# A rewritten prologue for a quaternion memory layer in front of a six-layer transformer

**Trace summary.** How to read it: one execution, slowest core, us unless ns; L and a number is a source line. 1 busy time by engine, 2 the same in 40 slices (tenths; PEclk the granted TensorE clock), 3 DMA queues, 4 the chain that set the end, 5 groups by cost and what they waited for, 6 DMA issues and landing times.

```text
span 500.9 us, 12080 instructions; the slowest of 8 cores (496.9 to 500.9 us)
## 1 busy us (share of the span) xinstructions
PE 425.3 (85%) x4595; PEld 339.0 (68%) x4595; DVE 373.2 (75%) x818; ACT 332.3 (66%) x595; POOL 319.9 (64%) x234
## 2 busy tenths in 40 slices
PE   2656953679999999899899998999998999999684
PEld 2444852467777778678677777777777787787563
DVE  4589864667878878878878878878878788788332
ACT  2450012267789789789788778788887897887642
POOL 1066520767696687796787887966977966765300
PEclk9875755689999999999999999999999999999885
DMA  7950002625155155354253652463461741341300
GB/s 178 273 208 1 0 10 97 193 50 128 45 127 147 66 127 142 117 127 126 87 128 99 198 128 84 97 187 133 96 163 50 171 127 45 86 127 43 85 1 16
DMA packets 24776, 54.02 MB, mean 108 GB/s; under 512 B 2800, under 2 KB 6896, under 8 KB 24720
## 3 DMA queue, kind: packets, MB, share of 16 engines
q1 hardware_dynamic: 24720, 53.26, 39.5%
HBM read 42.43 MB, written 10.81 MB: 106 GB/s over the span
## 4 chain that ended last, share of the span: by engine, by line
PE 45%; POOL 21%; issue 13%; DVE 12%; ACT 5%; DMA 2%; SPq 1%; POOLq 0%; DVEq 0%
PE ps L730 9%; PE ps L725 9%; POOL u L364 8%; POOL u L377 5%; PE ps L776 5%; PE ps L838 5%; PE ps L818 5%; PE ps L875 4%; POOL sq L370 3%; PE ps L884 2%; DMA tr<-in_x 2%; POOL tabl L355 2%; ACT pr L530 2%; POOL frs L382 1%; POOL fdiag L387 1%
## 5 line engine op out<-in xcount | busy, mean ns | idle before, releaser
L1120 DVE TENSOR_TENSOR tr<-ps,tabl 128x1024 f32<-128x1024 f32 x80 | 96.2, 1221 | 40.2 <-ACT sq L500 40.1
L377 POOL TENSOR_TENSOR u<-u,rn 128x1024 f32<-128x1024 f32 x40 | 75.3, 1904 | 71.9 <-DVE rn L966 71.9
L364 POOL TENSOR_TENSOR u<-tr 128x512 f32<-128x512 f32 x80 | 100.9, 1278 | 21.8 <-DVE tr L1120 21.8
L500 ACT ACTIVATE sq<-ps 128x512 f32<-128x512 f32 x80 | 47.9, 599 | 50.5 <-PE ps L725 48.3
L725 PE MATMUL ps<-whi,xs 128*128 128x512 f32 x240 | 78.8, 411 | 0.0
L725 PE MATMUL ps<-wlo,xs 128*128 128x512 f32 x120 | 57.9, 483 | 8.0 <-DVE xs L1109 7.3
L725 PEld LDWEIGHTS ps<-whi,xs 128*128 128x128 f32 x240 | 48.0, 200 | 6.9
L526 ACT ACT_TABLE_LOAD x40 | 51.3, 1283 | 0.7
L370 POOL TENSOR_TENSOR sq<-sq 128x1024 f32<-128x1024 f32 x20 | 47.5, 2377 | 2.9 <-ACT sq L500 2.9
L522 ACT ACTIVATE kT<-ps 64x512 f32<-64x512 f32 x80 | 47.2, 590 | 2.3 <-PE ps L730 0.8
L349 POOL TENSOR_TENSOR wlo<-wraw,whi 128x1024 fp32r<-128x1024 f32 x18 | 42.8, 2380 | 4.8 <-DVE u L1044 4.8
(11 more groups left out here) (173 smaller groups left out, 850.8 us busy)
## 6 DMA issues: line engine op xcount, KB each, us to landing
vf<-v_scratch SPq DMA_DIRECT2D x80, 256.0 KB, 5.0
v_scratch<-vs SPq DMA_DIRECT2D x20, 512.0 KB, 2.7
wraw<-in_wqkv SPq DMA_DIRECT2D x18, 512.0 KB, 7.7
wo<-in_wo SPq DMA_DIRECT2D x6, 512.0 KB, 8.1
w<-in_w SPq DMA_DIRECT2D x6, 341.0 KB, 8.6
vf<-in_w SPq DMA_DIRECT2D x5, 341.0 KB, 9.5
w<-in_w SPq DMA_DIRECT2D x6, 192.0 KB, 8.5
tr<-in_x SPq DMA_DIRECT2D x3, 256.0 KB, 10.7
```

What stands on the lines that cost most here:

```text
L364: pool.tensor_tensor(uh[:, j, :, :, lo], th[:, j, :, 0, :, lo], th[:, j, :, 1, :, hi], ALU.add).then_inc(added, 1)
L377: pool.tensor_tensor(x, x, rn[:, g % 2, j * H:(j + 1) * H].unsqueeze(2).broadcast_to([P, H, DH]), ALU.mult).then_inc((q_normed, k_normed)[ ...
L500: act.activation(sq[:, c * 512:c * 512 + 512], ps[:, QK_BANK[c], :], ACT.Square).then_inc(squared, 1)
L1120: v.tensor_tensor(tr[:, c, :, :].rearrange("p s (h d) -> p s h d", d=DH), q, cs, ALU.mult).then_inc(rotated, 1)
```

**Starting point.**

- time of the kernel, median of 3 runs: 502.68 us (501.24 to 503.02)
- the profiled execution: 502.67 us
- span of the profiled core (the slowest of 8, 496.9 to 500.9): 500.9 us
- busy: TensorE, VectorE, ScalarE, GpSimd: 425.3, 373.2, 332.3, 319.9 us
- of these in the first 84 us: 46.04, 58.61, 21.11, 28.21 us

**Computes.**

```python
keys   = (h @ Wk.T + bk) as 32 quaternions;  keys /= max(norm(keys), 1e-12)
values = (h @ Wv.T + bv) as 32 quaternions
memory = cumsum(quat_mul(values, keys), over tokens)
r      = quat_mul(memory, quat_conj(keys)) / sqrt(position)
x1     = x + gate_a * (layernorm(r) * g + b) @ Wo.T + gate_a * bo
```

**Change tried.** Results and mathematics stay, up to rounding. Changed are the order and the form of the prologue:

- **Loads.** The identity comes alone ahead of x; the other constants, the bias rows and the quaternion masks come later. W1 of layers 2 to 5 is loaded when the prefix product is done, into od and pT instead of vf; layer 1's small weights come earlier.
- **Layer norms.** 1/sqrt is one power on GpSimd (`deviations`) instead of eight VectorE instructions. Group 1 has factors of its own.
- **Key norms.** `unit_keys` works on group 0, group 1, and groups 2 and 3 together. Its sums and one temporary lie in PSUM (bank 7), the other two in SBUF.
- **Quaternion product with the conjugate keys.** ScalarE writes a 4x4 matrix per key (`factors`, seven copies); VectorE multiplies it with the memory in PSUM and sums over four, in two halves. The division by sqrt(position) is gone: the layer norm's epsilon is multiplied by the position (C_EPS).
- **Output.** Gate, g and centring are folded into the output weights (`wo_c`), and x + gated bias + gated h is made ahead (`base_done`). The raw product r goes through `wo_c` and is scaled per token as it is added.
- **GpSimd.** kT and vf are cleared at the start, the weights are split ahead of the tables.
- **Feed-forward biases.** The 36 products stand behind `project(0, 5)` and `project(1, 5)` in the loop, 18 each.
- **First tile.** Tile 0 of xT is made first, one half of its rows by ScalarE and the other by VectorE.

The core of the diff, with eight columns of indentation taken off:

```diff
+ky, kw = (vs[:, 0, 256 * j:256 * j + 256] for j in range(2))
+wo_ga, diag_ga, b_rows, wo_g = (vs[:, 1, P * j:P * j + P] for j in range(4))
+wo_c, bo_ga = fsq[:, :], fdiag[0:1, :]
...
+retr, retrT = (pr[:, :, :].rearrange("p h n -> p (h n)")[:, 512 * j:512 * j + 512] for j in range(2))
...
+w1_early = [w1[0][:, :], w1[1][:, :]] + [od[:, 2 * DI * j:2 * DI * j + 2 * DI] for j in range(3)] + [pT[:, :, :].rearrange("p k n -> p (k n)")[:, 0:2 * DI]]
...
-    sp.dma_start(cst[:, :], cst_d).then_inc(in_cst, 16)
+    sp.dma_start(cst[:, C_ID:C_ID + P], cst_d[:, C_ID:C_ID + P]).then_inc(in_ident, 16)
...
-    sp.dma_start(wkv, wkv_d).then_inc(in_wkv, 16)
...
-            sp.dma_start(row[:, :], row_d.partition_broadcast(P)).then_inc(in_row, 16)
+            sp.dma_start(wkv, wkv_d).then_inc(in_wkv, 16)
+    sp.dma_start(cst[:, C_TRI:C_END], cst_d[:, C_TRI:C_END]).then_inc(in_cst, 16)
+    sp.dma_start(row[:, :], row_d.partition_broadcast(P)).then_inc(in_row, 16)
...
-    sp.dma_start(qm[:, :], qm_d).then_inc(in_qm, 16)
...
+    sp.dma_start(qm[:, :], qm_d).then_inc(in_qm, 16)
...
-    for L in range(1, LAYERS):
-        sp.dma_start(w1_early[L], w1_d[L * P:L * P + P, :]).then_inc(in_w1_early, 16)
...
-    sp.wait_ge(x_started, 2)
+    sp.wait_ge(mod_mm, 2)
+    sp.wait_ge(kv_done, GROUPS)
+    sp.wait_ge(ga_ready, 1)
     load_rest(1)
+    sp.wait_ge(pre_prod, 1)
+    for L in range(2, LAYERS):
+        sp.dma_start(w1_early[L], w1_d[L * P:L * P + P, :]).then_inc(in_w1_early, 16)
...
+    pool.memset(silu_row[:, :], 1.0).then_inc(cleared, 1)
+    pool.memset(kT[:, :, :, :], 0.0).then_inc(cleared, 1)
...
+    def deviations(n, first, tiles_):
...
+        pool.tensor_tensor(rstd[:, r], var1[:, r], exponent[:, :].broadcast_to([P, tiles_]), ALU.pow).then_inc(ln_inv, 1)
...
+    deviations(1, 0, 4)
+    pool.memset(vf[:, 1, :, :], 0.0).then_inc(frames_cleared, 1)
+    deviations(2, 4, 4)
+    deviations(3, 8, 8)
+    pool.wait_ge(in_ident, 16)
...
+    pool.wait_ge(k_copied, 1)
+    pool.tensor_copy(identb[:, :], ident).then_inc(masks_ready, 1)
+    for m, c in enumerate((C_MASK, C_MASK1)):
+        pool.tensor_copy(maskb[:, m, :, :], cst[:, c:c + 2 * W].unsqueeze(1).broadcast_to([P, 8, 2 * W])).then_inc(masks_ready, 1)
     pool.wait_ge(v_copied, 1)
...
+    for j in range(PARTS):
+        weights_low(0, j)
+    pool.wait_ge(pre_rows, 1)
     pool.wait_ge(in_scl, 16)
     pool.wait_ge(in_tab, 16)
     for h in range(2):
         tables(0, h)
-    pool.wait_ge(k_unit, GROUPS)
...
-        weights_low(0, j)
-    pool.memset(kT[:, :, :, :], 0.0).then_inc(cleared, 1)
-    pool.wait_ge(f_bsum, 1)
-    pool.memset(vf[:, :, :, :], 0.0).then_inc(frames_cleared, 1)
+    deviations(4, 0, 4)
+    deviations(5, 0, 4)
...
+    normalised_group(2)
+    modulated(1)
+    normalised_group(3)
+    act.wait_ge(in_cst, 16)
+    act.activation(b_rows, one, ACT.Copy, scale=vec[:, V_B:V_B + 1])
+    act.wait_ge(ga_ready, 1)
+    act.activation(wo_g, wo_ga, ACT.Copy, scale=vec[:, V_G:V_G + 1]).then_inc(wo_scaled, 1)
+    squared_keys(0)
+    modulated(2)
+    act.wait_ge(wo_centred, 1)
+    act.activation(wo_c, ps[:, 6, 0:D], ACT.Copy).then_inc(wo_ready, 1)
+    squared_keys(1)
+    modulated(3)
...
+    act.wait_ge(k_unit, 1)
...
+    act.activation(f4[:, :, 0:4], k4, ACT.Copy)
+    act.activation(f4[:, :, 5:16:5], k4[:, :, 0:1].broadcast_to([P, P, 3]), ACT.Copy)
+    act.activation(f4[:, :, 4:13:4], k4[:, :, 1:4], ACT.Copy, scale=-1.0)
+    act.activation(f4[:, :, 7:10:2], k4[:, :, 2:4], ACT.Copy)
+    act.activation(f4[:, :, 14:15], k4[:, :, 1:2], ACT.Copy)
+    act.activation(f4[:, :, 11:14:2], k4[:, :, 1:3], ACT.Copy, scale=-1.0)
+    act.activation(f4[:, :, 6:7], k4[:, :, 3:4], ACT.Copy, scale=-1.0).then_inc(factors_ready, 1)
+    squared_keys(2)
+    squared_keys(3)
...
+    for half in range(2):
+        act.wait_ge(retr_trans, half + 1)
+        act.activation(retrT[:, 256 * half:256 * half + 256], ps[:, (4, 7)[half], 0:256], ACT.Copy).then_inc(retr_copied, 1)
...
+    act.activation(tokens(xT, 0, 0), ps[r, 6, 0:P], ACT.Identity, bias=vec[r, V_SB:V_SB + 1], scale=vec[r, V_CB:V_CB + 1]).then_inc(x_started, 1)
+    act.wait_ge(x3h_trans, 2)
+    act.activation(xT[r, 1 + P:1 + N], ps[r, 7, 0:N - P], ACT.Identity, bias=vec[r, V_SB:V_SB + 1], scale=vec[r, V_CB:V_CB + 1]).then_inc(x_started, 1)
...
+    for j, m in enumerate(MOD_ORDER):
+        mm = pe.matmul(ps[:, 7, j:j + 1], wmod[:, m, :], small[:, 3:4], start=True, stop=True)
+    mm.then_inc(mod_mm, 1)
+    gate_rows(0)
...
     transpose_x(0)
-    project_kv(0)
+    gate_rows(1).then_inc(mod_mm, 1)
+    pe.wait_ge(in_wkv, 16)
+    project_kv(0, 0)
     transpose_x(1)
...
+    project_kv(0, 1)
+    project_kv(1, 0)
+    transpose_x(2)
+    project_kv(1, 1)
+    pe.wait_ge(in_cst, 16)
+    pe.wait_ge(mod_copied, 1)
+    pe.wait_ge(wo_scaled, 1)
+    pe.matmul(ps[:, 6, 0:D], cst[:, C_CEN:C_CEN + P], wo_g, start=True, stop=True).then_inc(wo_centred, 1)
+    project_kv(2, 0)
+    transpose_x(3)
+    project_kv(2, 1)
+    project_kv(3, 0)
...
+    def pre_sums(b):
...
+        pe.wait_ge(k_unit, b + 1)
+        pe.wait_ge(v_copied, b + 1)
+        if b == 1:
+            pe.wait_ge(h_done, 3)
+        for t in range(4 * b, 4 * b + 4):
+            mm = pe.matmul(ps[:, 4, 0:P], vv[:, t * P:t * P + P], kh[:, t * P:t * P + P], start=(t == 4), stop=(t == SEQ // P - 1))
         if b == GROUPS - 1:
...
+            mm.then_inc(pre_prod, 1)
...
+    pe.wait_ge(wo_ready, 1)
+    pe.matmul(ps[:, 6, :], cst[0:1, C_ONE:C_ONE + P], bo_ga.unsqueeze(1).broadcast_to([1, NT, D]), start=True, stop=True)
+    pe.matmul(ps[:, 6, :], b_rows, wo_ga.unsqueeze(1).broadcast_to([P, NT, D]), start=False, stop=True, skip_group_check=True)
+    for t in range(NT):
+        mm = pe.matmul(ps[:, 6, t * P:t * P + P], hT[:, t * P:t * P + P], diag_ga, start=False, stop=True, skip_group_check=True)
+    mm.then_inc(base_done, 1)
...
+    def transpose_retr(half):
+        pe.wait_ge(retr_done, half + 1)
+        for t in range(2):
+            mm = pe.transpose(ps[:, (4, 7)[half], t * P:t * P + P], by_tile(retr)[:, 2 * half + t, :], ident)
+        mm.then_inc(retr_trans, 1)
+    def attention_out(half):
+        pe.wait_ge(retr_copied, half + 1)
+        for t in (2 * half, 2 * half + 1):
+            mm = pe.matmul(ps[:, 0, t * P:t * P + P], by_tile(retrT)[:, t, :], wo_c, start=True, stop=True)
+        if half:
+            mm.then_inc(attn1_out, 1)
+    transpose_retr(0)
+    attention_out(0)
+    transpose_retr(1)
+    attention_out(1)
+    pe.wait_ge(x3h_done, 1)
+    pe.transpose(ps[:, 6, 0:P], by_tile(x3h)[:, 0, :], ident).then_inc(x3h_trans, 1)
...
+    def ffn_biases(layers):
+        if 0 in layers:
...
+            pe.wait_ge(in_w1_early, 16 * (LAYERS - 2))
+            for i in range(2):
+                pe.wait_ge(in_w1[i], 16)
+            pe.wait_ge(in_prm, 16)
+        for L in layers:
+            for h in range(2):
+                for k in range(3):
+                    i, c0 = BIAS_COL + 6 * L + 3 * h + k, DI * h + P * k
+                    mm = pe.matmul(ps[0:KT[k], BIAS_BANK, i:i + 1], w1_early[L][:, c0:c0 + KT[k]], prm[:, L, L_B:L_B + 1], start=True, stop=True)
+        if LAYERS - 1 in layers:
+            mm.then_inc(f_bsum, 1)
...
         mm.then_inc(qk_projected if c < 4 else v_projected, 1)
+        if c == 5 and g < 2:
+            ffn_biases(range(3 * g, 3 * g + 3))
...
+        v.tensor_scalar(var1[:, r], stat2[:, r, 1], LN_EPS, None, ALU.add).then_inc(ln_var, 1)
...
+        r = slice(first, first + n)
+        v.wait_ge(ln_inv, count)
...
+        v.wait_ge(in_row, 16)
+        linked(v.tensor_tensor(wo_ga, woa, ga, ALU.mult))
+        linked(v.tensor_tensor(diag_ga, ident, ga, ALU.mult))
+        v.tensor_tensor(bo_ga, row[0:1, R_BO:R_BO + D], ga[0:1, :], ALU.mult).then_inc(ga_ready, 1)
...
-        c = slice(P * groups[0], P * (groups[0] + n))
-        for b in groups:
+        s, a = (ps[:, 7, 256 * j:256 * j + P * n] for j in range(2))
+        y, w = ky[:, 0:P * n], kw[:, 0:P * n]
+        for j, b in enumerate(groups):
             v.wait_ge(k_squared, b + 1)
-            linked(v.tensor_reduce(kss[:, P * b:P * b + P], ksq[b // 2][:, group(b % 2)].rearrange("p (q c) -> p q c", c=4), AX, ALU.add))
-        linked(v.tensor_scalar(kss[:, c], kss[:, c], NORM_GUARD, None, ALU.max))
-        for newton in rsqrt(krn[:, c], kss[:, c], kra[:, c], krb[:, c]):
-            linked(newton())
+            linked(v.tensor_reduce(s[:, P * j:P * j + P], ksq[b // 2][:, group(b % 2)].rearrange("p (q c) -> p q c", c=4), AX, ALU.add))
+        linked(v.tensor_scalar(s, s, NORM_GUARD, None, ALU.max))
...
+        linked(v.scalar_tensor_tensor(a, y, SEED_SCALE, s, ALU.mult, ALU.mult))
+        linked(v.scalar_tensor_tensor(a, a, SEED_SCALE, y, ALU.mult, ALU.mult))
+        linked(v.tensor_scalar(w, a, THIRD[0], THIRD[1], ALU.mult, ALU.add))
+        linked(v.tensor_tensor(a, a, w, ALU.mult))
```

(60 more changed lines are left out.)

228 lines of the change are left out of this document (96 added, 132 removed).

**Forecast.** The prediction took the chain, almost everywhere on VectorE, up to the first tile's input as the bound: 20.3 us gained there less 3.6 given back in the loop, -16.7 from 502.67, gives 486.0 us, range 480.5 to 493.

**Outcome.** New time over old: 0.9666, so faster.

| | us |
|---|---|
| before, median of 4 runs | 502.51 (501.24 to 503.02) |
| after, median of 4 runs | 486.15 (484.27 to 486.88) |
| ratio after to before | 0.9666, 95% interval 0.9627 to 0.9706 |
| forecast | 486.0, range 480.5 to 493.0 |
| profiled execution, before and after | 502.67 and 485.54 |

The median is 0.15 us from the forecast. That is closer than the steps behind it deserve: several were off by over a microsecond, in opposite directions. Medians are over all executions, while the ratios leave out those in which one die ran slower at a lower clock (one each in e2, e4, e11 and e12).

The account below looks back on a forecast made before the run.

Parts of the forecast that it names:

- the mark: End of rest_of_x(0), when the first tile's input is ready: 84.02 us before, forecast at 62 to 64.
- the lock: VectorE instructions with two SBUF inputs, or in two-port mode, and GpSimd ones reading SBUF exclude each other for a whole instruction.
- (1): Start to first unit keys: earlier x and GpSimd's power bring them at 26.5 instead of 28.70, 2.2 us gained.
- (2): To the last unit keys: with PSUM operands VectorE runs unstretched, 43.4 instead of 47.67, 4.3 us gained so far.
- (3): To the prefix's row sums: only 16 of 24 TensorE instructions follow the last keys; 48.4 instead of 55.09, gained 6.7.
- (4): To the retrieved vectors: two products and two reductions replace gates and ten quaternion instructions; 54.6 instead of 64.51, gained 9.9.
- (5): Retrieved vectors to end of rest_of_x(0): shorter chain of norms and additions, 62.3, gained 21.7, before a deduction for hand-overs.
- The deduction of 1.4 us for fourteen hand-overs: Hand-overs between engines ahead of the first projection: 0.1 us each taken off the 21.7 gained, leaving 20.3.
- (6): Bias products in the loop behind project(0,5) and project(1,5): 1.0 and 2.6 us, together 3.6 given back, bounds 2.0 and 7.2.
- rival (a): Biases in the loop cost in full as the clock falls to 1.2 GHz: 8.4 instead of 3.6, 490.8 us; chance 0.18.
- Rival (b): PSUM operands don't free VectorE; key norms wait for GpSimd, last keys at 49 instead of 43.4: 491.6 us; chance 0.08.
- rival (c): Everything overlaps: the prologue gains 22.7 and the first half of the biases is free: 482.0 us; chance 0.13.

Follow-up runs that it names:

- e2: Changed kernel with all 72 bias instructions behind project(0,5) and none behind project(1,5): 487.48 us, ratio to before 0.9694.
- e4: Changed kernel with the sum and temporary of unit_keys in SBUF instead of PSUM: 500.31 us, ratio to before 0.9952.
- e11: The changed kernel itself, measured again without any edit: 487.59 us, ratio to before 0.9696.
- e12: Changed kernel with biases spread: layer 0 behind the memory's last sum, 1 and 2 behind the output product, 3 to 5 behind project(0,5); second measurement: 481.89 us.
- e8: Changed kernel with the second half's 36 bias instructions moving 64 columns instead of one, those bias products left out of the result: 485.32 us, ratio 0.9661.

**Why the prediction came out.**

- **The bound, the mark and the lock: right.** The gain is that of the mark (21.5 on the mean), and the place of the operands of `unit_keys` was a condition for it: without it e4 loses 13 of these microseconds.
- **(1) and (2), unit keys at 26.5 and 43.4: nearly right,** with 27.21 and 43.77. Two sizes in it missed in opposite directions. The power took 1.02 us for four columns and 1.63 for eight, where I had put 0.57, the 128x1 form of the earlier trace rows. Group 2 and 3's x kept VectorE waiting for nothing, as its statistics began at 12.35 behind the chain of group 1.
- **(3), row sums at 48.4: 1.1 too late.** I had put the 16 products behind the last keys at 1.2 GHz (3.7 us). On core 7 they ran at the upper level, and VectorE waited 1.82 for them. That was luck: I had the price of the other level, and it varies by core. In the same execution they took 3.68 us on core 0, and on cores 1 and 4 they began 0.8 us late behind slower products, so VectorE waited 2.8 to 3.2 there.
- **(4) and (5), steps of 6.2 and 7.7: 6.1 and 8.8.** In (5) the power with its hand-overs took 1.2 and 1.1 us (I had 0.65 twice); the four additions (1.12) and the other rows were as forecast. The lead of 1.1 that (3) had given was lost here.
- **The deduction of 1.4 us for fourteen hand-overs: wrong.** The walk without it gave 62.3, and 62.26 was measured. As I read it, the 0.29 and 0.46 that I charged per linked instruction held a link already, but no run tells it apart. The stretches of the walk were off by +0.4 (to the last keys), -1.4, -0.1 and +1.1 us, which cancel: the walk's own hit on the mark is partly luck.
- **(6), the biases, 1.0 and 2.6: wrong in both sizes.** The first half costs nothing: it ends inside a hole that still shows 1.94 us idle behind it (TensorE, core 7). The second costs 4.1 us up to tile 2, of which 1.3 its length (I had 2.6) and 2.8 the clock. I had seen that the old block ran at 1.2 GHz and took it for rival (a), with 5.9 for this half, and then weighed against it that the clock was full from 104 us on. That was a statement about the loop of before, which has one-column products by the pair and no block of them. The whole of mark to end grew by 4.4, against 3.6.
- **Rival (b) had the wrong price.** Its mechanism, an operand that waits for GpSimd, is what e4 shows. I had priced it by the waits of one stretch, 5.6 us, and its chain of consequences cost 13. As a rival it would have meant some 499, outside the range. The 482.0 of rival (c) needs the second half at its lower bound of 2.0; with 2.6 the sum gives 482.6.

The two misses of the sum, 1.4 too much taken off the gain (1.2 on the mean of the cores) and 0.8 too little given back, largely cancel, and that is luck. The 485.54 us of the profiled execution are the 502.67 less 17.1; the forecast had 16.7.

**What to carry to other kernels.**

Price an operand that makes an instruction wait for another engine by what hangs on the late result, not by the stretched instructions alone: two scratch operands of the key norms cost some 0.9 us of rate in PSUM and 13 us at the mark in SBUF. Small products that fill a hole are free only if they end in it, and if the work behind them is dense they can take the clock with them. Put them in holes ahead of idle time, or give them more columns (64 here) where the weight load sets their pace anyway. Hand a result over in halves where the next engine has a chain of its own to run.

**What the runs showed of the hardware.**

- 36 one-column instructions in a row, each with its weight load, let the granted clock fall to its lower level on all eight cores behind them, on core 7 for some 7 us (0.71, 0.50 and 0.59 over 92 to 100); with 64 columns they take the same time (2.50 and 1.36 us against 2.45 and 1.33), and it stays at 1.00 (e8).
- The 16 products behind the last keys took 1.95 us at the full clock (after, core 7) and 3.78 at half of it (e4, core 3).
- GpSimd's power takes 568 ns for one column, 1.02 us for four and 1.63 for eight: about 0.15 us per column.
- With the old load order one and the same load reached VectorE at 12.69 us or before on one core and at 16.28 on another, in one execution.
